# Local attention heads and a quantised feed-forward put into one stage

## What was changed

The feed-forward stage is taken out, and its work is put into the steps of the heads. Step numbers `s` run on to 91. The feed-forward of sequence `n` begins at step `FIRST + 8 n = 23 + 8 n`: the norm of `x`, a step later the transposes, and then the 6 tiles of hidden channels, one a step (`hidden`), on 256 tokens in place of 512. The exponential of a pair is cut into two of half the width, PSUM buffers are regrouped (one bank for the context in place of two), the low part of `h` moves from VectorE to GpSimd, the weights' codes are loaded and converted within the stage, and the output of a sequence is stored as soon as it is final.

```diff
         ins = pool.tensor_tensor(shift, self.minus_mean[:, of, r, :], rstd, ALU.mult)
-        if not of:
-            ins.then_inc(self.factors_ready, 1)
+        ins.then_inc(self.x_factors if of else self.factors_ready, 1)
...
-def windowed_heads(nc, m, a):
+def heads_and_feed_forward(nc, m, a):
 
     PAIRS = HEADS1 // 2
     STEPS = NSEQ * PAIRS
     SCALE = HD ** -0.5
+    ZERO = 128.0
     JOBS = HEADS1 + 1
     RING = 3
     LOADS = 28
-    LST, LPV, LCOPY, LBACK, LNORM, LSUM = 11, 12, 13, 14, 15, 16
+    LST, LPV, LCOPY, LBACK, LNORM, LSUM = 11, 12, 13, 13, 14, 15
+    FIRST = PAIRS + LSUM
+    HXN, HTURN, HUP, HHID, HDOWN, HOUT, HADD = 0, 1, 2, 3, 5, 11, 12
+    UP = KT * HIDT * P
+    CODES = 2 * UP + HIDT * D
+    HALFWAY = CODES // 2
+    CONVERT = PAIRS + LST + 1
...
+        codes = sb("codes", [P, CODES], I32)
+        wts = sb("qweights", [P, CODES], F32R)
+        scales = sb("qscales", [P, 2 * HIDT])
+        s_down = sb("s_down", [P, D])
+        xn = sb("n3_xn", [P, 2, 2 * D])
+        xt = sb("n3_xt", [P, 2, 2, KT, T], F32R)
+        gated = sb("qgated", [P, 2, T])
+        hid = sb("qhid", [P, 2, T])
+        h = sb("qh", [P, 2, 2, T], F32R)
+        s_ps = [bank(f"ws_ps{k}") for k in range(2)]
+        st_ps = [bank(f"wst_ps{k}") for k in range(2)]
+        o_ps = bank("wo_ps")
+        up_ps = [bank(f"qu_ps{k}") for k in range(2)]
+        down_ps = bank("qo_ps")
...
+        z = Residual(nc, ctx, m, "r3", 1)
...
+        def feed(s, lag):
+            n, left = divmod(s - FIRST - lag, PAIRS)
+            return n if left == 0 and 0 <= n < NSEQ else None
+        def hidden(s, lag):
+            n, k = divmod(s - FIRST - lag, PAIRS)
+            return (n, k, n * HIDT + k) if k < HIDT and 0 <= n < NSEQ else None
...
             load(1)
             load(2)
+            sp.dma_start(codes[:, :], m.io["codes"]).then_inc(codes_in, 16)
+            sp.dma_start(scales[:, :], m.io["scales"]).then_inc(small, 16)
+            sp.dma_start(s_down[:, :], m.io["s_down"]).then_inc(small, 16)
...
+                if (n := feed(s, HOUT)) is not None:
+                    z.factors(pool, 0, n, 0)
+                if (n := feed(s, HADD)) is not None:
+                    z.add(pool, n, 0)
+                if job := hidden(s, HHID):
+                    n, k, g = job
+                    pool.wait_ge(h_high, g + 1)
+                    wait(pool, down_done, g - 1)
+                    pool.tensor_tensor(h[:, g % 2, 1, :], hid[:, g % 2, :], h[:, g % 2, 0, :].bitcast(F32), ALU.subtract).then_inc(h_low, 1)
...
+            def up(n, k, g):
+                if k == 0:
+                    if n == 0:
+                        pe.wait_ge(low_codes, 1)
+                        pe.wait_ge(high_codes, 1)
+                    pe.wait_ge(xt_low, n + 1)
+                wait(pe, hid_ready, g - 1)
+                for o, base in ((0, 0), (1, UP)):
+                    for kt in range(KT):
+                        for part in range(2):
+                            mm = pe.matmul(up_ps[g % 2][:, o, :], wts[:, base + (kt * HIDT + k) * P:base + (kt * HIDT + k + 1) * P],
+                                           xt[:, n % 2, part, kt, :], start=kt == 0 and part == 0, stop=kt == KT - 1 and part == 1)
+                mm.then_inc(up_done, 1)
+            def down(n, k, g):
+                if k == 0:
+                    wait(pe, down_out, n)
+                pe.wait_ge(h_low, g + 1)
+                for t in range(2):
+                    for part in range(2):
+                        mm = pe.matmul(down_ps[:, t, :], h[:, g % 2, part, t * P:(t + 1) * P],
+                                       wts[:, 2 * UP + k * D:2 * UP + (k + 1) * D], start=k == 0 and part == 0 and t == 0,
+                                       stop=k == HIDT - 1 and part == 1, skip_group_check=True)
+                mm.then_inc(down_done, 1)
 
             for s in ALL:
...
+                    if u == 0 and (job := hidden(s, HUP)):
+                        up(*job)
...
+                if job := hidden(s, HDOWN):
+                    down(*job)
...
+                if (n := feed(s, HTURN)) is not None:
+                    pe.wait_ge(xn_ready, n + 1)
+                    wait(pe, hid_ready, n * HIDT)
+                    for u in range(2):
+                        for kt in range(KT):
+                            mm = pe.transpose(up_ps[1][:, kt, u * P:(u + 1) * P], xn[:, n % 2, u * D + kt * P:u * D + (kt + 1) * P], m.ident[:, :])
+                    mm.then_inc(turned, 1)
...
+                if s == CONVERT:
+                    act.wait_ge(codes_in, 16)
+                    act.activation(wts[:, HALFWAY:], codes[:, HALFWAY:], ACT.Copy, bias=-ZERO).then_inc(high_codes, 1)
...
-                if q := at(s, LST):
-                    g = q[0] * PAIRS + q[1]
-                    act.wait_ge(st_done, g + 1)
-                    wait(act, pv_done, g // 2 - 1)
-                    act.activation(probs[:, g % 4].rearrange("p u k t -> p (u k t)"), st_ps[g % 2].rearrange("p u k t -> p (u k t)"),
-                                   ACT.Exp, scale=SCALE).then_inc(exp_ready, 1)
                 if (i := group(s, LCOPY)) is not None:
                     act.wait_ge(pv_done, i + 1)
                     wait(act, back_done, i - 1)
-                    act.copy(context[:, i % 2, :], o_ps[i % 2][:, 0, :]).then_inc(context_ready, 1)
+                    act.copy(context[:, i % 2, :], o_ps[:, 0, :]).then_inc(context_ready, 1)
+                if q := at(s, LST):
+                    g = q[0] * PAIRS + q[1]
+                    wait(act, pv_done, g // 2 - 1)
+                    for u in (1, 0):
+                        act.wait_ge(st_done[u], g + 1)
+                        act.activation(probs[:, g % 4, u].rearrange("p k t -> p (k t)"), st_ps[u][:, :, :].rearrange("p k t -> p (k t)"),
+                                       ACT.Exp, scale=SCALE).then_inc(exp_ready, 1)
+                if job := hidden(s, HHID):
+                    n, k, g = job
+                    act.wait_ge(hid_ready, g + 1)
+                    wait(act, down_done, g - 1)
+                    act.copy(h[:, g % 2, 0, :], hid[:, g % 2, :]).then_inc(h_high, 1)
+                if job := hidden(s, HUP):
+                    n, k, g = job
+                    act.wait_ge(up_done, g + 1)
+                    wait(act, hid_ready, g - 1)
+                    act.activation(gated[:, g % 2, :], up_ps[g % 2][:, 0, :], ACT.Silu, scale=scales[:, k:k + 1]).then_inc(gated_ready, 1)
                 if (n := last(s, LNORM)) is not None:
                     x.norm(act, n, 0)
+                if (n := feed(s, HADD)) is not None:
+                    z.norm(act, n, 0)
+                if (n := feed(s, HXN)) is not None:
+                    act.wait_ge(x.x_factors, n + 1)
+                    wait(act, turned, n - 1)
+                    for u in range(2):
+                        t = 2 * n + u
+                        ins = act.activation(xn[:, n % 2, u * D:(u + 1) * D], m.x[:, t * D:(t + 1) * D], ACT.Identity,
+                                             scale=m.rstd[:, t:t + 1], bias=m.shift[:, t:t + 1])
+                    ins.then_inc(xn_ready, 1)
+                if (n := feed(s, HTURN)) is not None:
+                    act.wait_ge(turned, n + 1)
+                    wait(act, up_done, (n - 1) * HIDT)
+                    act.copy(xt[:, n % 2, 0, :, :], up_ps[1][:, :, :]).then_inc(xt_high, 1)
...
+                if job := hidden(s, HHID):
+                    n, k, g = job
+                    dve.wait_ge(gated_ready, g + 1)
+                    wait(dve, h_low, g - 1)
+                    dve.scalar_tensor_tensor(out=hid[:, g % 2, :], in0=up_ps[g % 2][:, 1, :], scalar=scales[:, HIDT + k:HIDT + k + 1],
+                                             in1=gated[:, g % 2, :], op0=ALU.mult, op1=ALU.mult).then_inc(hid_ready, 1)
...
+                if (n := feed(s, HTURN)) is not None:
+                    dve.wait_ge(xt_high, n + 1)
+                    dve.tensor_tensor(xt[:, n % 2, 1, :, :], up_ps[1][:, :, :], xt[:, n % 2, 0, :, :].bitcast(F32), ALU.subtract).then_inc(xt_low, 1)
+                if (n := feed(s, HOUT)) is not None:
+                    dve.wait_ge(down_done, (n + 1) * HIDT)
+                    dve.tensor_tensor(m.branch[:, n * 2 * D:(n + 1) * 2 * D].rearrange("p (u d) -> p u d", u=2), down_ps[:, :, :],
+                                      s_down[:, :].rearrange("p (u d) -> p u d", u=1).to_broadcast([P, 2, D]), ALU.mult).then_inc(down_out, 1)
+                    z.moments_branch(dve, n, 0, down_out, n + 1)
...
-        windowed_heads(nc, m, a)
+        heads_and_feed_forward(nc, m, a)
...
         mixture(nc, m)
         windowed_attention(nc, m)
-        quantised_feed_forward(nc, m)
```

More of the change, by code:

```diff
@@ L256, in __init__ @@
         self.factors_ready = sem("factors_b")
+        self.x_factors = sem("factors_x")
         self.normed_ready = sem("normed_ready")
@@ L600, in latent_heads @@
```

(189 more changed lines are left out.)

## The computation

```python
x = x + _layernorm(_L1_attn_ref(_layernorm(x), Wq, bq, Wk, bk, Wv, bv))
x = x + _layernorm(_L1_ffn_ref(_layernorm(x), wq_gate, s_gate, wq_up, s_up, wq_down, s_down))

def _L1_ffn_ref(x, wq_gate, s_gate, wq_up, s_up, wq_down, s_down):   # 704 hidden channels
    def _qlinear(x, wq, scale):
        W = (wq.astype(jnp.float32) - 128.0) * scale[:, None]
        return jnp.einsum('bsd,hd->bsh', x, W)
    gate = jax.nn.silu(_qlinear(x, wq_gate, s_gate))
    up = _qlinear(x, wq_up, s_up)
    return _qlinear(gate * up, wq_down, s_down)
```

## The kernel as it stood

| | |
|---|---|
| time, median of 3 runs | 1266.59 us (1262.67 to 1271.98) |
| profiled execution: its own time / span | 1264.4 us / 1263.1 us |
| TensorE matmul busy | 976.9 us (77%) |
| VectorE busy | 914.6 us (72%) |
| ScalarE busy | 699.5 us (55%) |
| GpSimd busy | 637.6 us (50%) |
| granted TensorE clock, 1020 to 1060 us (heads) | 0.63 |
| granted TensorE clock, 1180 to 1240 us (feed-forward) | 1.00 |

### Its profile

The page is one execution under the profiler, slowest core; times in us unless marked ns, Lnnn a source line. Parts: engine busy times, 40 slices in busy tenths (PEclk is TensorE's granted clock), DMA queues, the critical chain, the costliest instruction groups (busy, mean ns, idle before and its releaser), DMA issues. The chain is left out here.

```text
span 1263.1 us, 23536 instructions
## 1 busy us (share of the span) xinstructions
PE 976.9 (77%) x6698; PEld 838.3 (66%) x6698; DVE 914.6 (72%) x2691; ACT 699.5 (55%) x1813; POOL 637.6 (50%) x596
## 2 busy tenths in 40 slices
PE   3389999999999976673878988890694678775895
PEld 2279999999999965562767877780482344442674
DVE  4789999999999966877656677773464566754464
ACT  5357777777777645462656666561520354555453
POOL 5567777777777744386686666664200011111032
PEclk9779999999999996666999999895795666786897
DMA  6098000000000018123567776564263132301001
GB/s 225 1 267 226 1 0 0 0 0 0 0 0 0 0 25 331 44 103 119 119 129 116 111 137 116 101 95 88 92 228 108 53 91 55 97 7 76 5 25 43
DMA packets 83369, 102.00 MB, mean 81 GB/s; under 512 B 9925, under 2 KB 73176, under 8 KB 82904
## 3 DMA queue, kind: packets, MB, share of 16 engines
q1 hardware_dynamic: 66680, 80.00, 21.2%
q0 software_dynamic: 16608, 21.01, 10.4%
HBM read 51.47 MB, written 49.22 MB: 80 GB/s over the span
## 5 line engine op out<-in xcount | busy, mean ns | idle before, releaser
L1133 POOL DMA_INDIRECT sums<-y,token_ids x94 | 146.3, 1557 | 73.2 <-ACT y L1210 51.2
L739 POOL TENSOR_TENSOR probs<-probs,inv 128x256 f32<-128x256 f32 (+1 forms) x128 | 125.9, 1003 | 100.3 <-DVE inv L767 100.3
L1428 PE MATMUL up_ps<-up_high_w,xt 128*128 (+1 forms) x440 | 143.2, 368 | 17.5 <-issue 9.8
L818 DVE TENSOR_TENSOR qpart<-qb,trig 64x512 f32<-64x512 f32 x128 | 136.1, 1063 | 7.8 <-ACT qb L685 4.9
L291 POOL TENSOR_TENSOR r_rstd<-r_ve,minus_half 128x2 f32<-128x2 f32 x24 | 17.1, 714 | 239.3 <-DVE r_ve L279 239.3
L723 ACT ACTIVATE probs<-probs,neg 128x128 f32<-128x128 f32 (+1 forms) x256 | 113.9, 460 | 2.3 <-DVE neg L788 2.3
L1836 PE MATMUL ws_ps<-k_stack,q_stack 50*128 50x256 f32 x256 | 72.3, 410 | 54.0 <-DVE wtop L1928 25.1
L1428 PEld LDWEIGHTS up_ps<-up_high_w,xt 128*128 128x128 f32 x440 | 86.6, 204 | 34.5 <-issue 32.6
L1928 DVE TENSOR_REDUCE wtop<-ws_ps 128x2 f32<-128x512 f32 x128 | 82.7, 687 | 34.6 <-PE ws_ps L1836 34.4
L1909 ACT ACTIVATE wprobs<-wst_ps 128x1024 f32<-128x1024 f32 x64 | 65.4, 1024 | 73.1 <-PE wst_ps L1861 73.0
L1836 PEld LDWEIGHTS ws_ps<-k_stack,q_stack 50*128 50x128 f32 x256 | 50.1, 256 | 77.3 <-DVE wtop L1928 39.0
(11 more groups left out here) (246 smaller groups left out, 3475.9 us busy)
## 6 DMA issues: line engine op xcount, KB each, us to landing
sorted<-blank SPq DMA_DIRECT2D x2, 6227.5 KB, 28.6
shared_space<-sorted SPq DMA_DIRECT2D x94, 132.5 KB
qk_scratch<-wqk SPq DMA_DIRECT2D x16, 512.0 KB, 3.3
q_stack<-qk_scratch SPq DMA_DIRECT2D x96, 64.0 KB
k_stack<-qk_scratch SPq DMA_DIRECT2D x96, 64.0 KB
up_raw<-in_up SPq DMA_DIRECT2D x8, 704.0 KB, 10.3
sums<-blank SPq DMA_DIRECT2D x2, 1152.0 KB, 29.5
codes<-in_codes SPq DMA_DIRECT2D x1, 2304.0 KB, 8.8
```

What stands on the lines that cost most here:

```text
L739: ins = pool.tensor_tensor(probs[:, j % 4, :, cols], probs[:, j % 4, :, cols], inv[:, j % 4, t:4:2].rearrange("p (u o) -> p u o", o=1).to_ ...
L818: ins = dve.tensor_tensor(qpart[a:a + 64, :].rearrange("p (u t) -> p u t", u=2), qb[z:z + 64, r, :].rearrange("p (u t) -> p u t", u=2), w[ ...
L1133: pool.indirect_dma_start(m.io["sums"][q][j % 2], bass.IndirectOffsetOnAxis(ids[:, tile_number(i) % 8:tile_number(i) % 8 + 1], 0), y[:, i ...
L1428: mm = pe.matmul(out, xt[:, r, part, kt * P:(kt + 1) * P], weights(of, kt), start=kt == 0 and (part, of) == (0, 0), stop=last and kt == KT ...
```

## On the chip

Run time went up by 6.3%.

The changed kernel takes 1343.39 us (median; 1339.46 to 1348.14), against 1266.05 us for the kernel before on the same chip. The ratio is 1.0634, with a 95% interval of 1.0594 to 1.0673: 6.3% slower. The profiled execution took 1348.14 us, the longest of the four, with a span of 1346.8 us.

What follows compares the result with a forecast made beforehand. ScalarE, with table loads, was taken to bound the mixed steps: step 25 at 1030, plus 198, 30 and 17 us to near 1275, then 20, 10 and 14 to 1319, so 1320 us; range 1275 to 1365.

Steps and rivals of the forecast that it cites:

- That an exponential and a Silu are a table load apart, both ways: On ScalarE, steps 25 to 74: each exponential-to-Silu switch, either way, loads a table for 1.283 us; 76 loads, 97.5 us.
- That the loads lie on the path: In 38 steps with both functions, ScalarE's work is 4.7 us, 2.57 of it loads; 5.2 us a step with waits.
- That 44 us would be left behind the last exponential: After step 74: ten feed-forward steps without heads 20 us, the last sequence's norm and transposes 10, the close 14.
- where step 25, the first with a Silu, begins: Start of the head steps: step 25 begins 14 steps behind the first exponential, at 1026, or 1030 with the weights' conversion.
- The strongest other way: Loads hide in ScalarE's waits or TensorE clocks higher: 50 steps of 2.9 us, end near 1220; faster by over 1%: 0.12.

## Afterwards

### Why the prediction was right, and where it was short

The forecast was 1320 us, in a range of 1275 to 1365, and slower with a chance of 0.83. The kernel took 1343.39 us, and the main cause of the slowdown is the one that was named: Exp and Silu alternate in one in-order list of ScalarE, and each of the 76 switches has a table load of 1.283 us. With Copy in place of the feed-forward's Silu, and nothing else changed, 75 of the loads are gone and the time falls by 78.8 us, to the ratio 1.0009 with the kernel before: as much as the whole slowdown of 6.3%. A second cost, a stall at the stage's start worth 17.8 us, was not forecast; with both gone the kernel is 1.2% faster than the one before.

**That an exponential and a Silu are a table load apart, both ways: right.** It was read from four loads in another stage of the same program and was 38 and 38 at 1283 ns each in this one. The Trainium skill ("ScalarE activation tables: per-element evaluation and per-set limits", section "What a function is on this engine") states the price: two functions in different sets are one load of 1283 ns apart. The trace agrees, with 1283 as the least, the median and the most.

**That the loads lie on the path: right.** The forecast took 5.2 us for a step that holds both functions, from 4.7 us of ScalarE's work and some waits, and 17 us for all norms and splits: 215 us for 38 steps. They took 214 us; the shortest of them are 4.47 us from one exponential to the next with hardly a gap, and others 5.4 to 8.5 us. The 12 steps among them without a Silu were put at 2.46 us each, the step of before, 30 us in all, and took 37.5. Steps 25 to 74 were put at 245 us; from the first exponential of step 25 (1051.15 us) to the end of the last (1302.7) they took 251.6.

**That 44 us would be left behind the last exponential: right.** It was 44.1 us, where the kernel before had 115.4.

**The step that failed: where step 25, the first with a Silu, begins.** The forecast left the first exponential at 991.5 us and put step 25 at 1026, or 1030 with the weights' conversion. The first exponential came at 1019.0 and step 25 at 1051.15. Of these first 27.5 us, 3.4 are a later begin of the stage, and 24.1 lie between its first scores and its first exponential. That start was taken over unchanged, though the change puts loads and waits there: VectorE and ScalarE wait at the head of their lists for the feed-forward's scales, which queue behind all the other loads of the stage, and the first row maxima stand still for 38 us. With that wait moved to step 20 alone, the kernel took 1322.08 us, 17.8 us less. The sum of 1319 us was short of the span, 1346.8, by 27.8, as much as the first exponential came late. That the rest of the sum came out is in part luck: the 14 steps up to step 25 took 32.1 us where 38.5 had been said, and steps 25 to 74 took 6.6 more than said, so that two misses cancel.

**The strongest other way, 1220 us if the loads hid or TensorE's clock rose: too low.** The loads did not hide. With the loads and the stall both gone the kernel took 1242.1 us: the clock did rise, to 0.93 over the steps, but a sequence still took 26.6 us, 3.3 us a step and not 2.9. So even free of both costs the spreading is worth 1.2%, since the steps grow by 41.5 us and the tail shrinks by 71.0.

A second-order effect was not priced: what TensorE's clock adds. With half of the switches taken out the kernel took 1317.15 us, only 24.6 us less; in its first sequence and its last steps TensorE, at a mean clock of 0.64 and 0.72, was busy for about 0.9 of the time, and only 1.2 and 2.9 us came back there. And with the late wait alone, two sequences with the same loads took 38.1 us at a mean clock of 0.82 and 41.0 at 0.71. The five middle steps were 26.8 us in both; the difference lies in the first step with a Silu (6.3 us at a clock of 1.00, 7.5 at 0.69) and in the two steps without one (5.0 at 0.93, 6.7 at 0.50). The changed kernel has the slow kind, as in its sequence from 1090.3 us on (7.7 us at 0.67 and 6.8 at 0.50). So of what each of its sequences gets back without the loads, up to some 3 us may be the clock's.

### What to carry to other kernels

Before two stages are laced together step by step, list the functions that each engine would then alternate between: ScalarE's table load, one per stage before, comes back at every switch, and on an engine that then sets the pace nearly all of it is paid (with 15.4 us of loads gone from a sequence, it was 14.4 us shorter, the clock's rise included). And look at every wait that moves with the work: one for a small load that is used 25 steps later stood at the head of an in-order list and cost 18 us. Put such waits beside the first use. Small loads ahead of large ones may help as well; no run here changed the order of the loads.

### What the runs showed of the hardware

TensorE's granted clock was lower where the loads on ScalarE held up the steps. In one sequence with the loads it was a mean of 0.71 between the two levels, 1.2 and 2.4 GHz, with TensorE busy for 33.0 of 41.0 us; with the loads gone, and the same matmuls, it was 0.97, busy for 23.9 of 26.6 us. So with the loads TensorE's own work also looked longer, by 9 us a sequence, and a reader of the busy shares alone (0.81 for TensorE, 33.7 of 41.0 or 0.82 for ScalarE) could not have told which of the two was the limit. The loads are not the only thing that goes with a low clock: ahead of the first Silu (1012.9 to 1052.0 us), the kernel with Copy had a mean of 0.59, with TensorE busy for 34.7 of 39.1 us. Beside that, a table load follows closely on the instruction ahead: the cast ended at 1140.45 us, the load ran from 1140.46 to 1141.74, and Silu began at 1141.76.
